# Five graph hops: rows as two float32r words instead of three bfloat16 pieces, counts streamed instead of resident

### Which function is being tuned?

```python
# N = 3125 nodes, 50000 edges, C = 256, K = 5; loops added at every node
norm = dis[row] * w * dis[col]                 # dis = 1/sqrt(degree)
xs, h = [x], x
for _ in range(K):                             # the five hops
    h = segment_sum(norm[:, None] * h[col], row, num_segments=n)
    xs.append(h)
H = stack(xs, axis=1)
S = sigmoid(H @ lin_w.T + lin_b)               # one gate for each row and hop
out = sum(S * H, axis=1)
```

### What does the change do?

- The matrix gets its identity in the `counts` stage, by two small extra products for each of 50 windows; the resident copy in SBUF, its load and the adding of the identity are gone.
- The scaled rows are two float32r words, `high = round(h * dis)` and `h * dis - high`, in one of two SBUF buffers (`g.pieces`), read by one hop while the other is written for the next. Nothing of them goes to DRAM.
- A product is one matmul of 512 float32r columns with float32r weights. The counts are read from DRAM anew in each hop, 13 transfers of two columns of blocks each (runs of 512 B) into three buffers, and ScalarE widens them from float16 to float32r, five blocks (128x640) at a time, into ten slots.
- The running sum stays in SBUF (`g.x_sum`), from `combine_start` to slice attention.

The core of the diff:

```diff
+        def self_edges(i, w):
+            half, column = divmod(w * WIN, HALF)
+            for n in range(column // self.COLS, (column + WIN - 1) // self.COLS + 1):
...
+                pe.matmul(whole[i][:, n, lo - n * self.COLS:hi - n * self.COLS], self.own_dst[:, half, :],
+                          self.own_src[:, lo - column:hi - column], start=False, stop=False, skip_group_check=True)
...
-                load_counts(act, g)
...
-                count_themselves(dve, g)
...
 def combine_start(nc, g, io):
...
-                    dve.scalar_tensor_tensor(left, h[b % TURN], g.dis[:, b:b + 1], high, ALU.mult,
-                                             ALU.subtract).then_inc(rested, 1)
+                    dve.scalar_tensor_tensor(first[:, b, D:2 * D], h[b % TURN], g.dis[:, b:b + 1], first[:, b, 0:D], ALU.mult,
+                                             ALU.subtract).then_inc(parted, 1)
...
-                    dve.tensor_copy(mid, left).then_inc(middled, 1)
...
-                    dve.tensor_tensor(low, left, mid, ALU.subtract).then_inc(parted, 1)
...
 def hops(nc, g, io):
...
+            @block.sync
             def _(sp):
...
+                    sp.dma_start(columns[n % STAGES][:, :, 0:hi - lo], counts[:, :, lo:hi]).then_inc(came[n % STAGES], 16)
...
+            @block.scalar
+            def _(act):
+                def widen(m, c):
...
+                    act.activation(weights[:, q % SLOTS_W, :, :],
+                                   columns[n % STAGES][:, c * GROUP:(c + 1) * GROUP, b % 2 * P:(b % 2 + 1) * P],
+                                   ACT.Copy).then_inc(widened, 1)
...
+            @block.tensor
+            def _(pe):
+                for m in range(ALL):
+                    k, b = divmod(m, NB)
+                    if m >= BANKS:
+                        pe.wait_ge(read, after(m - BANKS + 1))
+                    for c in range(GROUPS):
+                        q = m * GROUPS + c
+                        pe.wait_ge(widened, after(q + 1))
+                        if k and not b:
+                            pe.wait_ge(split, after((k - 1) * NB + (c + 1) * GROUP))
+                        for i in range(GROUP):
+                            t = c * GROUP + i
+                            mm = pe.matmul(sums[m % BANKS][:, :], weights[:, q % SLOTS_W, i, :], g.pieces[k % 2][:, t, :],
+                                           start=(t == 0), stop=(t == NB - 1))
+                        mm.then_inc(used, 1)
 
             @block.vector
             def _(dve):
...
+                    link(dve.tensor_scalar(now, bank[:, D:2 * D], dis, None, ALU.mult))
+                    link(dve.scalar_tensor_tensor(now, bank[:, 0:D], dis, now, ALU.mult, ALU.add))
+                    dve.sem_inc(read, 1)
+                    link(dve.tensor_tensor_reduce(junk[:, :], now, w[:, :], 1.0, 0.0, ALU.mult, ALU.add, dot[:, i:i + 1]))
+                    dve.sem_inc(dotted, 1)
+                    if k < HOPS - 1:
+                        link(dve.tensor_scalar(following[:, b, 0:D], now, dis, None, ALU.mult))
+                        dve.scalar_tensor_tensor(following[:, b, D:2 * D], now, dis, following[:, b, 0:D], ALU.mult,
+                                                 ALU.subtract).then_inc(split, 1)
+                        dve.wait_ge(split, after(m + 1))
+                    dve.wait_ge(gated, after(m + 1))
+                    link(dve.scalar_tensor_tensor(g.x_sum[:, b, :], now, gate[:, i:i + 1], g.x_sum[:, b, :], ALU.mult, ALU.add))
...
 def slice_tokens(nc, g, a, io):
...
-                load_rows(sp, a.x, g.x_gcn, rows_came)
```

More of the change, by code:

```diff
@@ L41 @@
 F32, I32, F16, BF16 = mybir.dt.float32, mybir.dt.int32, mybir.dt.float16, mybir.dt.bfloat16
+F32R = mybir.dt.float32r
 def after(count):
@@ L835, in tables_on_vector @@
         link(dve.memset(self.key[:, ET:], 0.0))
+        link(dve.tensor_copy(self.own_src[:, :], g.ident[:, 0:WIN]))
+        for half in range(2):
+            link(dve.tensor_scalar(self.own_dst[:, half, :], self.half16[:, :], self.lane[:, 0:1], 0.5 * half, ALU.subtract,
+                                   ALU.is_equal))
         link(dve.scalar_tensor_tensor(self.key[:, 0:ET], upper, 0.5, g.dst_f[:, :], ALU.mult, ALU.add))
@@ L1839, in _ @@
                 by_parity(pe, body)
[L1842 to L1888, removed]
 def combine_start(nc, g, io):
@@ L2049, in hops @@
-    assert (NB - TOGETHER) % 2 == 0 and TOGETHER == 3
+    GROUP = 5
+    GROUPS = NB // GROUP
+    SLOTS_W = 2 * GROUPS
+    LOADS = -(-NB // 2)
+    STAGES, BANKS, TURN = 3, 4, 2
+    ALL = HOPS * NB
     with ExitStack() as ctx:
         s = Space(nc, ctx, "hop")
[L2052 to L2055, removed]
-        narrow = [t[:, 0:D] for t in slim]
-        here = [s.pool_sem(f"here{c}") for c in range(NB // CHUNK)]
-        read_last = [s.sem(f"read_last{c}") for c in range(NB // CHUNK - 1)]
-        passed = s.sem("passed")
-        kept, saved, came = ([s.sem(f"{n}{i}") for i in range(2)] for n in ("kept", "saved", "came"))
-        summed, read = ([s.sem(f"{n}{i}") for i in range(TOGETHER)] for n in ("summed", "read"))
-        together = [(b, b % 2, b // 2, b, 0) for b in range(TOGETHER)]
-        def rest(eng, body, upto=ROUNDS):
-            with eng.Fori(0, upto) as j:
-                body(couple(j))
-        def couple(j):
-            return [(3 + 2 * j, 1, 1 + j, 0, 1 + j), (4 + 2 * j, 0, 2 + j, 1, 1 + j)]
-        with s.block() as block:
-            @block.gpsimd
-            def _(pool):
-                def load(k, c):
-                    pool.dma_start(hs[:, c * CHUNK:(c + 1) * CHUNK, :],
-                                   g.hop_parts[bass.ds((k % 2) * NP + c * CHUNK * P, CHUNK * P), :].rearrange(
-                                       "(b p) d -> p b d", p=P)).then_inc(here[c], 16)
-                for c in range(NB // CHUNK):
-                    load(0, c)
-                with pool.Fori(0, HOPS - 1) as k:
-                    for c in range(NB // CHUNK):
-                        last = (c + 1) * CHUNK
-                        products = (read_last[c], k + 1) if last < NB else (summed[1], OF_SET[1] * (k + 1))
-                        for done, count in (products, (kept[0], 16 * (TURNS[0] * k + (last + 1) // 2)),
-                                            (kept[1], 16 * (TURNS[1] * k + last // 2))):
-                            pool.wait_ge(done, after(count))
-                            pool.sem_inc(passed, 1)
-                        load(k + 1, c)
@@ new lines, in hops @@
+        columns = [s.sb(f"columns{i}", [P, NB, 2 * P], F16) for i in range(STAGES)]
+        weights = s.sb("weights", [P, SLOTS_W, GROUP, P], F32R)
+        w, bias, junk = s.sb("w", [P, D]), s.sb("bias", [P, 1]), s.sb("junk", [P, D])
+        h = [s.sb(f"h{i}", [P, D]) for i in range(TURN)]
+        dot, gate = s.sb("dot", [P, TURN]), s.sb("gate", [P, TURN])
+        sums = [s.ps(f"sums{i}") for i in range(BANKS)]
+        given, linked, came = s.sem("given"), s.sem("linked"), [s.sem(f"came{i}") for i in range(STAGES)]
@@ L2095, in _ @@
+        widened, used, read, dotted, gated, split = (
+            s.sem(n) for n in ("widened", "used", "read", "dotted", "gated", "split"))
+        counts = g.count_rows.rearrange("(t p a) n -> p t (a n)", p=P, a=2)
+        with s.block() as block:
             @block.sync
             def _(sp):
-                gate.load(sp, io)
-                with sp.Fori(0, HOPS) as k:
-                    def body(blocks):
-                        for b, i, j, bank, nth in blocks:
-                            turn = k * TURNS[i] + j
-                            sp.wait_ge(saved[i], after(16 * turn))
-                            sp.dma_start(acc[i][:, :], g.x_gcn[bass.ds(b * P, P), :]).then_inc(came[i], 16)
-                        for b, i, j, bank, nth in blocks:
-                            turn = k * TURNS[i] + j
-                            sp.wait_ge(gate.split[i], after(turn + 1))
-                            sp.dma_start(hop_parts(g, (k + 1) % 2, b),
-                                         gate.parts[i][:, :, :].rearrange("p n d -> p (n d)")).then_inc(kept[i], 16)
-                            sp.wait_ge(gate.added[i], after(turn + 1))
-                            sp.dma_start(g.x_gcn[bass.ds(b * P, P), :], acc[i][:, :]).then_inc(saved[i], 16)
-                    body(together[0:2])
-                    body(together[2:3])
-                    rest(sp, body)
@@ new lines, in _, with gate_of @@
+            @block.scalar
+            def _(act):
+                def widen(m, c):
+                    k, b = divmod(m, NB)
+                    n = k * LOADS + b // 2
+                    q = m * GROUPS + c
+                    if not c and b % 2 == 0:
+                        act.wait_ge(came[n % STAGES], after(16 * (n // STAGES + 1)))
+                    if q >= SLOTS_W:
+                        act.wait_ge(used, after(q - SLOTS_W + 1))
+                    act.activation(weights[:, q % SLOTS_W, :, :],
```

(64 more changed lines are left out.)

174 lines of the change are left out of this document (26 added, 148 removed).

### Where does the old version spend its time?

One profiled execution on the slowest core, in us unless ns is written; L12 is line 12 of the kernel. 1 busy time (PEld: TensorE's weight loads), 2 busy tenths in 40 slices (PEclk: granted clock), 3 DMA queues, 4 the chain that ended last, 5 costly groups with the idle time before them and its releaser, 6 DMA issues. The chain is left out here.

```text
span 3860.4 us, 62402 instructions
## 1 busy us (share of the span) xinstructions
PE 2773.3 (72%) x16126; PEld 1809.8 (47%) x16126; DVE 2074.3 (54%) x4784; ACT 667.2 (17%) x1447; POOL 1013.8 (26%) x987
## 2 busy tenths in 40 slices
PE   5488846374866553578861995089999999997767
PEld 2244435333644353245651774056565656564445
DVE  6577759866754366567741002934444444444553
ACT  5455510041100010300000221300000000000321
POOL 0000007353777537767762001100000000000000
PEclk9799977687988775899985997599999999998887
DMA  3111145222444454245547332231313131312001
GB/s 141 24 43 43 43 140 192 83 66 78 121 113 114 114 173 154 91 138 161 163 132 287 113 118 97 92 104 56 106 57 107 57 107 56 104 60 87 0 12 35
DMA packets 210809, 384.25 MB, mean 100 GB/s; under 512 B 36335, under 2 KB 159072, under 8 KB 207462
## 3 DMA queue, kind: packets, MB, share of 16 engines
q1 hardware_dynamic: 118138, 183.28, 13.8%
q0 software_dynamic: 50384, 139.33, 12.9%
q10 hardware_dynamic: 42160, 60.20, 4.4%
HBM read 271.16 MB, written 112.35 MB: 99 GB/s over the span
## 5 line engine op out<-in xcount | busy, mean ns | idle before, releaser
L2154 PE MATMUL hop_wide<-hop_hs,counts 128*128 128x512 bf16 x3125 | 1017.2, 379 | 158.3 <-DMA hop_hs<-hop_parts 158.3
L658 POOL DMA_INDIRECT gat_ring<-hx_rows,src_i x784 | 820.7, 1047 | 337.2 <-issue 232.8
L2156 PE MATMUL hop_narrow<-hop_hs,counts 128*128 128x256 bf16 x3125 | 852.4, 273 | 0.0
L2154 PEld LDWEIGHTS hop_wide<-hop_hs,counts 128*128 (+1 forms) x3125 | 306.0, 98 | 529.0 <-issue 161.4
L1507 PE MATMUL agg_acc<-agg_msg,agg_oh 128*128 x976 | 275.9, 436 | 122.7 <-DVE agg_oh L1419 122.6
L2156 PEld LDWEIGHTS hop_narrow<-hop_hs,counts 128*128 (+1 forms) x3125 | 306.0, 98 | 35.6
L2128 DVE TENSOR_SCALAR hop_h<-hop_narrow,all_dis 128x256 f32<-128x256 f32 x125 | 60.4, 483 | 475.0 <-PE hop_narrow L2156 470.5
L1507 PE MATMUL agg_acc<-gat_ring,agg_oh 128*128 x976 | 260.6, 410 | 71.1 <-DVE agg_oh L1416 68.3
L934 PE MATMUL cnt_acc<-cnt_oh 128*128 x1352 | 259.3, 335 | 63.1 <-issue 36.2
L849 DVE TENSOR_SCALAR cnt_oh<-cnt_number,cnt_column 128x1600 f16 x490 | 297.6, 639 | 8.0 <-issue 2.7
L1507 PEld LDWEIGHTS agg_acc<-agg_msg,agg_oh 128*128 128x128 f32 x976 | 197.3, 212 | 196.4 <-issue 163.4
(11 more groups left out here) (409 smaller groups left out, 3592.2 us busy)
## 6 DMA issues: line engine op xcount, KB each, us to landing
look_part<-src_low SPq DMA_DIRECT2D x28, 896.0 KB, 5.6
hop_hs<-hop_parts POOLq DMA_DIRECT2D x25, 960.0 KB, 6.0
hop_parts<-hop_parts SPq DMA_DIRECT2D x125, 192.0 KB, 1.9
counts<-count_rows ACTq DMA_DIRECT2D x5, 4000.0 KB, 38.0
exp_w<-in_L_ffn_w SPq DMA_DIRECT2D x16, 1024.0 KB, 6.7
hop_acc<-x_gcn SPq DMA_DIRECT2D x125, 128.0 KB, 2.1
x_gcn<-hop_acc SPq DMA_DIRECT2D x125, 128.0 KB, 1.8
count_rows<-cnt_out SPq DMA_DIRECT2D x34, 400.0 KB, 2.4
```

Source lines behind the costliest of these rows:

```text
L658: pool.indirect_dma_start(out=self.ring[:, t % RING, :], out_offset=None, in_=self.g.hx_rows, in_offset=bass.IndirectOffsetOnAxis(ap=self. ...
L2154: pe.matmul(wide[bank][:, :], count, hs[:, t, 0:2 * D], start=(t == 0), stop=(t == NB - 1), skip_group_check=True)
L2156: return pe.matmul(narrow[bank], count, hs[:, t, 2 * D:3 * D], start=(t == 0), stop=(t == NB - 1), skip_group_check=True)
```

### How long did it take before?

| | before |
|---|---|
| time, median of 3 runs | 3864.73 us (3861.55 to 3870.93) |
| span of the profiled execution | 3860.4 us |
| PE busy | 2773.3 us (72%) |
| PEld busy | 1809.8 us (47%) |
| VectorE (DVE) busy | 2074.3 us (54%) |
| ScalarE (ACT) busy | 667.2 us (17%) |
| GpSimd (POOL) busy | 1013.8 us (26%) |
| DMA moved | 384.25 MB, mean 100 GB/s |
| first to last product of the hops | 2523.3 to 3544.0 us of the span |

### What was predicted before the run?

TensorE was taken to bound the hops. From 3865 us, less 320 (hops), 45 (resident load) and 30 (splitting, identity, reload), plus 8 (extra products), gave 3478; predicted 3475 us, range 3410 to 3620, 0.86 for faster.

### What happened to the run time?

The edit saved 9.9% of the run time.

| | before | after |
|---|---|---|
| median | 3865.61 us (3861.55 to 3870.93, 4 runs) | 3481.07 us (3479.96 to 3483.09, 4 runs) |
| span of the profiled execution | 3860.4 us | 3481.3 us |

The ratio is 0.9007, with a 95% interval of 0.8994 to 0.9019: 384.5 us less.

What follows compares the result with a forecast made beforehand.

Steps and rivals of the forecast that it cites:

- TensorE's columns set the hops: In the hops, TensorE is the bound; 3125 pairs of 768 columns become products of 512, 1021 to about 700 us, gain 320.
- One float32r product takes one pass over its columns: In the hops, a 512-column float32r product takes one pass and a few per cent, 0.22 to 0.23 us; no row showed it.
- the rival of 0.48 us a product: A float32r product costs one of two float32 records: hops 1510 us, about 4290 in all; slower outcomes together had 0.12.
- A few per cent for the wider weights: In the hops, wider weights add a few per cent to the bfloat16 rate of 0.218 us, giving 0.22 to 0.23 us.
- ScalarE and the stream stay under TensorE: In the hops, ScalarE needs 3.9 us a block against TensorE's 5.6; the stream needs 146 GB/s, where queues reached 407.
- The rival of a stream held to 80 GB/s by its runs: 512 B runs hold the stream: hops 1280 us, about 4060 in all; slower outcomes together had 0.12.
- 45 us from the resident load: In the routing stage, TensorE waits 64.7 us for a small transfer behind the resident load; 45 us expected back.
- 30 us from shorter splitting, no identity pass and no reload: Shorter splitting in the start stage, no identity pass and no reload for slice attention give about 30 us together.
- 8 us for the extra products: The extra products that the change adds cost about 8 us.

### Why was the prediction right?

**TensorE's columns set the hops: right.** I said that TensorE, busy for 836.6 of 840 us, was the bound, and that one product of 512 columns would replace 768 columns. The hops, first product to last, went from 1020.7 to 710.8 us, 309.9 us less, and TensorE is busy for all of a stretch of 560 us in them. That is the main cause of the gain. It is shown by putting two float16 words into the kernel before and changing nothing else: 3516.0 us, 349.6 of the 384.5 us that the whole change brought, 329.8 us of it in the hops and 14.9 us in the stage ahead of them, which splits the rows. The streaming, the widening and the on-chip buffers aren't what shortened the hops: the same float16 words with the stream have hops of 676.4 us, with the resident counts 690.9 us.

**One float32r product takes one pass over its columns: right, a little too cheap.** I had no row for it. Between the rate of bfloat16 (0.218 us) and half of a full float32 product (0.48 us) I chose a value near the first, 0.224 us. That was a guess, and it came out well: it is 0.2265 us in the steady stretch and 711.2 / 3125 = 0.2276 us over all. The hops came out 11 us longer than the 700 us of the sum, and the rival of 0.48 us a product, about 4290 us in all, fell. The Trainium skill (page "FP8 and Floating Point Precision", section "TensorE Precision Notes") gives full float32 four passes; with one full float32 word of 256 columns a product took 0.433 us, 1024 columns at 2.4 GHz and 6 ns, so the trace agrees, and that kernel took 4124.4 us.

**"A few per cent for the wider weights": the size was near, the reason is not shown and probably wrong.** In steady stretches a float32r matmul takes 13 ns more than its columns, with 512 of them (226.5 against 213.3 ns) as with 256 (119.9 against 106.7 ns); a float16 one takes 2.3 ns more. But a matmul of a full float32 product, with float32 weights loaded just as long by the record (190 ns), takes 2.4 ns more. So it goes with float32r and not with four-byte weights as such. What in float32r costs it stays open.

**ScalarE and the stream stay under TensorE: right, and with more room than I gave them.** 640 columns are recorded at 0.722 us (I said 0.7) but follow each other every 0.627 us when nothing stands between them. With the widening made in pieces of 128 columns, where I expected 3655 us if ScalarE was to run out of time, the kernel took 3481.8 us. The stream needed 142 GB/s (I said 146) and lost nothing in runs of 512 B or 256 B (3479.2 us); in runs of 128 B it lost 19 us. The rival of a stream held to 80 GB/s by its runs, about 4060 us, was far off.

**45 us from the resident load: right in kind, 40.5 us in size.** I expected 45 us back of the 64.7 us that TensorE waited behind the load of 20 MB. That wait fell to 10.7 us, but the next wait, for the experts' rows, grew from 15.0 to 28.6 us. Two runs show the cause from both sides: with that load put back into the changed kernel it took 3525.2 us, 44.1 us more; with the load moved into the experts' stage the kernel before took 3825.1 us, 41.1 us less.

**30 us from shorter splitting, no identity pass and no reload: right.** The stage before the hops is 23.5 us shorter, of which 20.3 us are its gating loop (50.8 to 30.5 us), the experts' stage 0.8 us and the end 8.6 us, 32.9 us together. The end is the reload: from the last product of the hops to slice attention's first work on the rows passed 15.6 us before and 6.8 us after. The identity pass was worth little. It kept VectorE busy for 5.1 us, but from the experts' last product to the gating loop the time fell only from 90.6 to 89.7 us.

**8 us for the extra products: too dear.** The trace has 56 of them, because most of the 50 windows need one and not two. Up to the end of the aggregation the profiled execution of after is 4.2 us longer, but profiled kernels with the same code there differ by up to 5.6 us. The means are 2018.2 us in four traces without the extra products and 2020.2 us in nine with them, so some 2 us, inside that scatter.

**The sum.** 3865 - 320 - 45 - 30 + 8 = 3478 us was forecast and 3481.1 us measured. The errors were small and partly cancelled: by the two profiled executions, the gain was put 10 us too high in the hops and 4.5 us too high in the routing stage, 3 us too low at the start and the end, and the extra products were put 4 us too dear. Together that would be 8 us off. That only 3 us remain is luck: the medians lie 5.4 us further apart than the two profiled spans.

**What the change did not need.** Its float32r words cost 34.4 us against float16 words in the same kernel (3446.7 us). And two edits of the kernel before, float16 words and the load moved, took 3470.7 us, less than the whole change. Two float16 words, the stream, and its first transfers issued a stage earlier took 3439.3 us.

### What carries over to other kernels?

Where TensorE is busy without a gap, count the columns that pass through it: fewer words for a value shorten it in proportion (768 to 512 columns, 1020.7 to 710.8 us), and other traffic removed at the same time pays only where a wait ends on it. Before choosing a wider type for fewer words, try the 16-bit type with the same number of words, where these hold the values closely enough: here it needed no widening and was 34.4 us faster. A large transfer that nobody needs soon holds up the small ones behind it; look for a long wait whose releaser is a tiny load, and move the large one to a stage whose queues have room.

### What did the runs show of the hardware?

- In stretches without a wait each float32r matmul costs 13 ns over its columns at 2.4 GHz (512 columns 226.5 ns, 256 columns 119.9 ns), each float16 matmul 2.3 ns (215.6 ns for 512). The Trainium skill (page "TensorE: Matmul & The Clock Gate", section "Wait — 56ns, not 53.3ns?") has about 2.5 ns for every matmul; the float16 and full float32 rows (2.3 and 2.4 ns) agree, the float32r rows don't.
- A weight load recorded at 193 ns doesn't keep matmuls from following each other every 120 ns.
- Durations recorded on ScalarE overlap by 93 to 95 ns when activations stand back to back: 0.722 us recorded and 0.627 us apart, 0.293 and 0.200 us. What ScalarE can do in a given time has to be worked out from that distance, or from busy time by count, not from the mean duration.
- The share of the DMA engines isn't occupied time. It read 0.56, 0.72 and 1.38 for the same stream at about 141 GB/s, in runs of 512, 256 and 128 B, and only at the last did TensorE wait.
- SyncE's issue of a transfer of 3200 runs took 0.36 us in the median with runs of 256 B and 3.23 us with runs of 128 B. A long issue is not only the work of issuing.
